# A one-layer vision block: a magnitude sum on another engine, and the values behind the first scores

## What was changed

ScalarE sums the magnitudes of the queries' weights, in two passes with an accumulator, right behind the inverse deviation; VectorE keeps only the keys' sum, and GpSimd's query scale waits for ScalarE's two passes. The values' signs move from ahead of the first query pass of ScalarE to behind it, the projection's signs behind the second. On TensorE the first step of the scores now stands ahead of the values of the first image pair.

```diff
@@ -335,7 +336,7 @@
             pool.tensor_tensor(xn[:].rearrange("p k i t -> p k (i t)"), xc[:].rearrange("p k i t -> p k (i t)"),
                                rstd[:, 0, None].to_broadcast([128, DT, N]), ALU.mult).then_inc(xn_done, 1)
 
-            pool.wait_ge(alpha_sum_done, 2)
+            pool.wait_ge(alpha_q_done, DT)
             pool.tensor_tensor(q_scale[:], alpha_sum[:, WQ, :, None].to_broadcast([128, DT, 2]),
                                parity_scaled[:, None].to_broadcast([128, DT, 2]), ALU.mult).then_inc(q_scale_done, 1)
             pool.wait_ge(q_scale_done, 1)
@@ -430,7 +431,9 @@
             signs(WQ)
             act.wait_ge(pool_const, AVERAGER_READY)
             inverse_deviation(0, VAR)
-            signs(WV)
+            act.wait_ge(ld_wn[WQ], 16)
+            for dt in range(DT):
+                act.activation(wq_copy[:, dt], wn[:, WQ, dt], ACT.Abs, accum_out=alpha_sum[:, WQ, dt:dt + 1]).then_inc(alpha_q_done, 1)
 
 
             def queries(mt):
@@ -441,8 +444,9 @@
             act.wait_ge(q_bias_done, 2)
             act.wait_ge(q_scale_done, 1)
             queries(0)
+            signs(WV)
+            queries(1)
             signs(WP)
-            queries(1)
 
 
             def values(n):
@@ -561,9 +565,8 @@
                 dve.tensor_scalar(xc[:, dt, :, 1:T], ps[:, EMB[dt], 0:NPATCH].rearrange("p (i t) -> p i t", i=IMAGES),
                                   vec_c[:, dt, 0:1], None, ALU.add).then_inc(xc_done, 1)
 
-            for m in (WK, WQ):
-                dve.wait_ge(ld_wn[m], 16)
-                dve.tensor_reduce(alpha_sum[:, m], wn[:, m], AX.X, ALU.add, apply_absolute_value=True).then_inc(alpha_sum_done, 1)
+            dve.wait_ge(ld_wn[WK], 16)
+            dve.tensor_reduce(alpha_sum[:, WK], wn[:, WK], AX.X, ALU.add, apply_absolute_value=True).then_inc(alpha_k_done, 1)
 
 
 
@@ -587,7 +590,7 @@
                                          op0=ALU.add, op1=ALU.mult).then_inc(k_pair_done, 1)
 
             queries(0)
-            dve.wait_ge(alpha_sum_done, 2)
+            dve.wait_ge(alpha_k_done, 1)
             keys(0)
             dve.wait_ge(k_bias_done, 1)
             keys(1)
@@ -875,10 +878,11 @@
                 mm.then_inc(yT_ps, 1)
 
 
+            scores(0)
             pe.wait_ge(sign_done, WV + 1)
             pe.wait_ge(xn_done, 1)
             values(0)
-            for q in range(QN):
+            for q in range(1, QN):
                 scores(q)
             values(1)
             turn(0)
```

More of the change, by code:

```diff
@@ L107, in vit_block @@
         wv_copy = sb("wv_copy", [128, DT, D])
+        wq_copy = sb("wq_copy", [128, DT, D])
         q_scale = sb("q_scale", [128, DT, 2])
@@ L196, in vit_block @@
         square_done, var_ps, log_done, rstd_done, xn_done = sems("square_done var_ps log_done rstd_done xn_done")
-        sign_done, alpha_sum_done, alpha_v_done = sems("sign_done alpha_sum_done alpha_v_done")
+        sign_done, alpha_k_done, alpha_q_done, alpha_v_done = sems("sign_done alpha_k_done alpha_q_done alpha_v_done")
         q_bias_done, k_bias_done, q_scale_done = sems("q_bias_done k_bias_done q_scale_done")
```

## The program it belongs to

```python
def _binarize(W):
    alpha = jnp.mean(jnp.abs(W), axis=tuple(range(1, W.ndim)), keepdims=True)
    B = W + jax.lax.stop_gradient(jnp.sign(W) - W)
    return alpha * B
...
q = split_heads(_binlinear(x, Wq, bq))
k = split_heads(_binlinear(x, Wk, bk))
v = split_heads(_binlinear(x, Wv, bv))
att = jnp.einsum('bhtd,bhsd->bhts', q, k) * scale
att = jax.nn.softmax(att, axis=-1)
y = jnp.einsum('bhts,bhsd->bhtd', att, v)
```

## Where the time went without the edit

| | us |
|---|---|
| measured, median of 3 runs (lowest to highest) | 60.74 (59.64 to 60.87) |
| profiled execution, span of the slowest core (core 7) | 58.2 |
| span of the shortest core (core 5) | 53.9 |
| TensorE busy | 52.4 |
| VectorE busy | 31.0 |
| ScalarE busy | 23.0 |
| GpSimd busy | 20.6 |

### Its profile

How to read it: one execution, slowest core, us unless ns; L and a number is a source line. 1 busy time by engine, 2 the same in 40 slices (tenths; PEclk the granted TensorE clock), 3 DMA queues, 4 the chain that set the end, 5 groups by cost and what they waited for, 6 DMA issues and landing times.

```text
span 58.2 us, 1091 instructions; the slowest of 8 cores (53.9 to 58.2 us)
## 1 busy us (share of the span) xinstructions
PE 52.4 (90%) x370; PEld 45.4 (78%) x370; DVE 31.0 (53%) x106; ACT 23.0 (40%) x58; POOL 20.6 (35%) x55
## 2 busy tenths in 40 slices
PE   4999988819999999997999999999999999999930
PEld 1329966719996778895979999999989898989910
DVE  1023259319079998867140357998778583250040
ACT  4424273285555879584040409845032500000000
POOL 2867679800633999830830000295000000000000
PEclk9999999995589999996555599999999999999999
DMA  0597999999999999999960000000000000000012
GB/s 0 152 253 139 252 283 200 272 267 279 352 324 284 332 366 338 335 349 349 318 265 37 0 11 0 0 6 0 0 0 0 0 0 11 0 0 0 0 35 70
DMA packets 3782, 8.56 MB, mean 147 GB/s; under 512 B 576, under 2 KB 1216, under 8 KB 3776
## 3 DMA queue, kind: packets, MB, share of 16 engines
q1 hardware_dynamic: 3744, 8.48, 48.2%
q0 software_dynamic: 32, 0.01, 0.2%
HBM read 8.33 MB, written 0.15 MB: 146 GB/s over the span
## 4 chain that ended last, share of the span: by engine, by line
PE 73%; DMA 14%; SPq 4%; ACT 2%; issue 1%; DVE 1%; ACTq 0%
PE ps L926 21%; PE ps L979 18%; DMA wT<-in_attn_wT 14%; PE ps L819 6%; PE ps L864 5%; PE ps L836 4%; PE ps L898 4%; PE ps L803 4%; PE ps L825 3%; PE ps L969 2%; PE ps L850 2%; SPq L230 2%; SPq L226 2%; PE ps L873 2%; ACT sign L412 1%
## 5 line engine op out<-in xcount | busy, mean ns | idle before, releaser
L979 PE MATMUL ps<-g,down 128*128 128x148 f32 x80 | 11.2, 293 | 0.0
L979 PEld LDWEIGHTS ps<-g,down 128*128 128x128 f32 x80 | 10.3, 190 | 0.4
L926 PE MATMUL ps<-xn,up 128*128 128x148 f32 x64 | 9.1, 293 | 0.0
L926 PEld LDWEIGHTS ps<-xn,up 128*128 128x128 f32 x64 | 8.3, 190 | 0.1
L797 PE MATMUL ps<-xT,tokw_c 128*128 128x144 f32 x24 | 5.6, 399 | 0.7 <-DVE tokw_c L543 0.7
L797 PEld LDWEIGHTS ps<-xT,tokw_c 128*128 128x128 f32 x24 | 4.9, 284 | 1.2 <-issue 0.6
L527 ACT ACTIVATE th<-ps 128x296 f32<-128x296 f32 x8 | 3.3, 418 | 5.8 <-DVE g L674 4.7
L680 DVE TENSOR_TENSOR g<-g,ps 128x296 f32<-128x296 f32 x8 | 3.4, 457 | 2.9 <-PE ps L969 2.9
L779 PE MATMUL ps<-const-float32-0.0 128*128 128x512 bf16 x8 | 3.6, 625 | 0.8 <-PEq L1052 0.8
L540 DVE TENSOR_SCALAR_CACHE_REDUCE w_copy_even<-tokw 128x256 f32<-128x256 f32 x3 | 1.3, 420 | 5.6 <-DMA tokw<-in_tok_w 5.6
L674 DVE SCALAR_TENSOR_TENSOR g<-th,ps 128x296 f32<-128x296 f32 x8 | 3.5, 455 | 1.1 <-ACT th L527 0.9
(11 more groups left out here) (141 smaller groups left out, 90.9 us busy)
## 6 DMA issues: line engine op xcount, KB each, us to landing
up<-in_up_w SPq DMA_DIRECT2D x5, 512.0 KB, 10.7
down<-in_down_w SPq DMA_DIRECT2D x5, 512.0 KB, 13.7
wT<-in_attn_wT SPq DMA_DIRECT2D x4, 256.0 KB, 8.0
tokw<-in_tok_w SPq DMA_DIRECT2D x3, 256.0 KB, 5.2
wn<-in_attn_w SPq DMA_DIRECT2D x3, 256.0 KB, 8.7
xT<-in_patches SPq DMA_DIRECT2D x3, 144.0 KB, 5.1
out_hT<-res SPq DMA_DIRECT2D x2, 74.0 KB, 1.7
vec<-in_vectors POOLq DMA_DIRECT2D x1, 6.0 KB, 3.1
```

Source lines behind the costliest of these rows:

```text
L926: mm = pe.matmul(ps[:, U_RING[j % 4], i * N:(i + 1) * N], up[:, PAIR * j + i, kt], tokens[:, kt], start=(kt == 0), stop=(kt == DT - 1))
L979: mm = pe.matmul(ps[:, ACC[dt], 0:N], down[:, PAIR * j + i, dt * 128:(dt + 1) * 128], g[:, j, i], start=(j == 0 and i == 0), stop=(j == NP ...
```

## Forecast, written ahead of the run

TensorE was taken to bound the kernel, without a hole from query and key products to scores; of a 0.5 to 0.7 us loss, 60.74 + 0.5 = 61.2 us, with 8 chances in 10 between 60.1 and 62.2 us.

## Timing with the edit

Change in run time: +2.4%.

| | before | after |
|---|---|---|
| measured, median of 4 runs each, us (lowest to highest) | 60.80 (59.64 to 60.87) | 61.13 (61.02 to 61.32) |
| ratio after / before, 95% interval | | 1.0237 (1.019 to 1.0285) |
| span of the slowest core, us | 58.2 (core 7) | 59.3 (cores 1 and 5) |
| spans of all cores, us | 53.9 to 58.2 | 56.8 to 59.3 |

The change made the kernel slower. The ratio is larger than the distance of the two medians (0.33 us, 0.5%) because it leaves out executions more than 1.5% above the fastest of their kernel, which are three of the four of the kernel before, so that it compares with a single one, of 59.64 us.

What follows compares the result with a forecast made beforehand.

Steps and rivals of the forecast that it cites:

- the hole: On TensorE, first scores wait from 17.33 to about 18.04 us for key pairs, values come behind: about 0.7 us idle.
- what was said of cores at full clock: There VectorE's freed time brings the key pairs forward, so the loss should be nearer 0.3 us.
- The prediction's step: On full-clock cores, VectorE without one magnitude sum makes the key pairs earlier, with a loss nearer 0.3 us.
- 0.5 to 0.7 us: Loss reaching the end on the slowest core, since all later work of TensorE is in the chain.
- That the sum is free on ScalarE: Two Abs passes, about 0.5 us each, end near 16.0 us, ahead of the first query pass at 16.63 us.
- The way to a faster kernel: If values' signs wait for their load on the last core, moving them saves more: about 60.1 us; over 2% faster: 0.06.
- The fear that the hole keeps the clock low: TensorE's clock stays low for longer: the main way to over 2% slower, chance 0.17.

Runs made afterwards that it cites:

- the second profile of the changed kernel: Profile of the whole change run again with no edit, against the kernel before on the same chip as its halves: 59.88 us, ratio 1.0119.
- the first comparison: The whole change against the kernel before, four runs each: 61.13 us against 60.80 us, ratio 1.0237.

## Afterwards

### Why the prediction was wrong

The forecast was 61.2 us after 60.74 us, a loss of about 0.8% through a hole on TensorE that the values had filled. The ratio came out at 1.0237 (1.019 to 1.0285), about three times the forecast loss. The direction and the hole were right; the size was not, and neither was what was said of cores at full clock. That the measured time, 61.13 us, lies beside 61.2 us is luck: the executions of the kernel before ran from 59.64 to 60.87 us, which is wider than the loss, and the ratio rests on the one of 59.64 us and not on the 60.74 us from which the forecast counted.

The main cause, shown with the order alone. Putting the first step of the scores ahead of the first values, and nothing else, lengthened the stretch from the inverse deviation to the first transposes of the probabilities from 5.04 to 5.90 us on cores at full clock, and the mean core span by 0.89 us; the whole change gave the same 5.90 us and 0.82 us. TensorE has the same work in both orders. Before, the 0.86 us of the values lay under the wait for the queries and keys; behind the first scores they lie in the chain, and the scores start no earlier for it (2.35 us after the deviation in both orders).

Point by point:

- That a hole opens and the values' work is only put off: right.
- The step that failed is the forecast that at full clock the loss is "nearer 0.3 us", because VectorE, freed of one sum, brings the key pairs forward. It was 0.86 us, the values' pass counted whole. With the sum gone VectorE sat idle for 0.72 us until TensorE's query product was there, and the key pairs started 1.08 us after the deviation as before. Nor would earlier key pairs have helped: GpSimd's first query pass, which the prediction left out, set the start of the scores. With GpSimd's tokens moved behind that pass the scores started at 2.05 us.
- The exception is a core whose weights load late. One full-clock core of the kernel before had its key pairs 0.42 us later than the others because VectorE's sums waited for a load. The prediction's step may hold there, but no run shows such a core with the sum moved.
- The sum of the forecast was made for the slowest core, where TensorE is at half clock in the products and the key pairs set the start: "0.5 to 0.7 us". Between the two slowest cores 0.84 us was measured, of which 0.61 us is the order (3.47 against 4.08 us from the key pairs to the transposes) and 0.23 us later key pairs. So this range was right, and in part by luck. The hole was 0.86 us and not 0.7 us, since the scores start 0.15 us after the key pairs in both orders; and 0.25 us came back because the values now run while the later scores would have waited for GpSimd's second query pass. What was wrong is to take the cost on that core for the kernel's: all eight cores in the second profile of the changed kernel were of the other kind.
- That the sum is free on ScalarE: right. Alone it left the stretch at 5.04 us, and with eight timed runs gave a ratio of 0.9981 (0.9903 to 1.0059).
- The way to a faster kernel, a core whose values' signs wait for their load: not seen on any core that ended last. One core of the kernel before waited 0.49 us for that load and still took 5.04 us for the stretch; the one that waited 0.77 us was the shortest of the eight. On the other full-clock cores ScalarE's first query pass ended 1.66 us after the deviation before and 1.67 us after, ahead of what the scores waited for.
- The fear that the hole keeps the clock low: not borne out, 0.939 mean granted clock against 0.937.

The 0.86 us are 1.4% of the 60.8 us. The rest of the 2.4% is not shown to be the order's: on another set of runs the whole change measured 1.0119 (1.0004 to 1.0233), and the kernel before against itself had medians 0.5% apart with runs from 58.13 to 60.95 us. The profiles show where such scatter lies, in both orders: the inverse deviation ends anywhere between 13.1 and 16.3 us; the tail from the first transposes takes about 34.5 us without a spell of half clock, 35.8 us with one of about two and a half of the 40 slices and about 36.8 to 37.3 us with one of about five, late last stores aside; and from VectorE's last result to the end it is 2.0 to 2.2 us on most cores but up to 3.8 us on some, with the kernel before as with the changed one (core 1 had 2.1 us in the first profile before and 3.4 us in the one after). Why the first comparison had longer heads on most cores stays open.

### What to carry to other kernels

Before work is moved out from under a wait, find what ends that wait and whether the change makes it end earlier; if it doesn't, the full length of the moved work is the cost, less any later wait that it fills in its new place. Read this on several cores: the slowest core of one profile (here at half clock in the products, with key pairs ending the wait, cost 0.61 us) can show another limit than most cores do (at full clock, with GpSimd's query pass ending it, cost 0.86 us). And where single executions of the slowest of eight cores spread over 58.13 to 60.95 us, a stretch between two fixed events of the trace tells a 0.86 us change from chance sooner than the time of the slowest core; the mean over all cores helps too, but over four executions it was still off by 0.4 us.

### What the runs showed of the hardware

GpSimd's query pass (128x148) took 0.46 us when it began 0.26 us before VectorE's key pairs (core 3 of the kernel before) and 1.07 us when it began 0.1 us after them; it then ended 0.35 us after they did. The other way round, with the tokens made behind the first query pass, the key pairs that began while GpSimd made the tokens took 1.17 us instead of 0.83 us, and the tokens, begun under other key pairs, 1.33 us instead of 0.81 us. The changed kernel's timeline on core 7:

```profile
15.11 0.83 DVE L587 SCALAR_TENSOR_TENSOR k_pair<-key,k_bias,pair_of 128x592 f32<-128x592 f32 x1
...
15.21 2.03 POOL L346 TENSOR_SCALAR q_par<-query,q_scale,q_bias 128x148 f32<-128x148 f32 x2
```

The two query passes stand as one piece of 2.03 us, each held behind key pairs of VectorE. The Trainium skill, "SBUF — State Buffer", section "Who interferes with whom", states that a VectorE instruction with two inputs in SBUF and a GpSimd instruction that reads SBUF contend, and that the one that begins first keeps the other out. The key pairs have two such inputs, and the durations above agree with it in both orders, except that the held query pass ended only 0.35 us after the key pairs, less than the 0.46 us that it takes alone.

Near a tie the start times of the trace do not tell who is first. On core 2 of the changed kernel the query pass began 0.08 us ahead of the key pairs and was still the one held (1.08 us, the key pairs 0.83 us). With only the magnitude sum moved to ScalarE, on one core the pass began 0.12 us ahead, took 0.46 us, and the key pairs took 0.96 us.
